# Relative-position attention on one core: band and strip transposes at other places in the step, shift rows turned by VectorE and GpSimd, token slots filled in the last head

### What is the reference?

```python
idx = jnp.clip(r[None, :] - r[:, None], -M, M) + M          # M = 128
rpk, rpv = rel_k[idx], rel_v[idx]
content = jnp.einsum('bhqd,bhkd->bhqk', q, k)
relative = jnp.einsum('bhqd,qkd->bhqk', q, rpk)
w = jax.nn.softmax((content + relative) / jnp.sqrt(hd), axis=-1)
out = jnp.einsum('bhqk,bhkd->bhqd', w, v) + jnp.einsum('bhqk,qkd->bhqd', w, rpv)
...
h = gelu(einsum('td,edh->eth', xf, W1)); y = einsum('eth,ehd->etd', h, W2)
out = einsum('etd,te->td', y, one_hot(argmax(xf @ Wg + bg)))
...
x = x + s * silu(g)
```

### What was edited?

Five things are edited in `attend`. (1) The band transposes of a step move on PE from its end to behind part 2, and ACT copies their result in the same step behind its part 2 instead of at the start of the next step; the strip transposes stay at the end. (2) The four small transposes of the shift rows leave PE; DVE turns the padded `shb` (128 x 4 x 32, bf16) in 32 x 32 blocks with one instruction into `shT`, behind part 3 of the step before the one in which PE did it. (3) ACT's copy of the shift rows leaves too; POOL makes four chained copies, one for each 32 rows of a block, from `shT` into `q_back`, and waits for the last. (4) PE's wait for that copy ahead of the strip transposes goes, as `prow` no longer shares their bank. (5) The 32 indirect DMAs that scatter token numbers into the slot table move from the second double head, one per step, to the last steps of the last one, two per step, and the load of the table to the end of `attend`.

```diff
+        shb = two("shb", [P, CH, 32], BF16)
+        shT = sb("shT", [P, CH, 32], BF16)
-        prow = psmall[0:SHIFTS, NEARW:512].bitcast(BF16)
...
@@ sync
-                    if hb == 2 and off == 2:
-                        sp.wait_ge(slots_filled, 16 * TILES)
-                        sp.dma_start(slots[:, :, :], dram["slots"]...).then_inc(slots_in, 16)
...
                 loop(step)
+                sp.wait_ge(slots_filled, 16 * TILES)
+                sp.dma_start(slots[:, :, :], dram["slots"]...).then_inc(slots_in, 16)
...
@@ gpsimd
+                    q = Step(hb, off - 6)
+                    if off % CH == 2 and q.valid:
+                        pool.wait_ge(rows_tp, q.count(4, q.r + 1))
...
+                        rows = q_back[q.par][ROWS:ALLROWS, q.r * CW:(q.r + 1) * CW].rearrange("p (g b c) -> p b g c", g=CH, b=P // 32)
+                        for b in range(P // 32):
+                            if b > 0:
+                                pool.wait_ge(rows_link, q.count(12, 3 * q.r + b))
+                            ins = nc.gpsimd.tensor_copy(rows[:, b], shT[32 * b:32 * b + SHIFTS, :, :])
+                            ins.then_inc(rows_link if b < P // 32 - 1 else rows_copied, 1)
+                        pool.wait_ge(rows_copied, q.count(4, q.r + 1))
...
-                    if hb == 1 and off < TILES:
-                        if off == 0:
+                    first = 2 * NB + 3
+                    if at_end(hb) and first <= off < first + TILES // 2:
+                        if off == first:
                             pool.wait_ge(slots_set, 16)
...
+                        for k in range(2):
+                            i = 2 * (off - first) + k
+                            pool.indirect_dma_start(out=dram["slots"][:, :], ...).then_inc(slots_filled, 16)
...
@@ tensor
-                        if u == 1 and off % CH == 2 and y.valid:
-                            shift_rows()
                         if u == (2 if w.s == 0 else 1) and w.valid:
                             key_values()
+                        if u == 2 and t.valid:
+                            turn_band()
...
                     if t.valid:
-                        bl = band_blocks(t.s)
-                        pe.wait_ge(band_ready, t.count(16, bl[-1] + 1))
-                        wait(pe, bandT_evac, t.count(16, t.s))
-                        for i in bl:
-                            b = t.s - i + 1
-                            mm = nc.tensor.transpose(pband[...], band[t.par][:, i, b * P:(b + 1) * P], con["ident"][:, :])
-                        mm.then_inc(bandT_mm, 1)
...
-                        if off % CH == 2 and y.valid:
-                            pe.wait_ge(rows_copied, y.count(4, y.r + 1))
                         for b in range(2):
                             mm = nc.tensor.transpose(pnear[...], pwin[t.r % 2][:, t.g, b * P:(b + 1) * P], con["ident"][:, :])
...
@@ vector
+                    def shift_rows():
+                        dve.wait_ge(shift_ready, shifted.count(4, shifted.r + 1))
+                        wait(dve, rows_copied, shifted.count(4, shifted.r))
+                        nc.vector.transpose(shT[...], shb[shifted.r % 2][...]).then_inc(rows_tp, 1)
...
+                        if u == CH - 1 and off % CH == 1 and shifted.valid:
+                            shift_rows()
...
@@ scalar
-                    if w.valid:
-                        near_keys()
...
-                        if u == 1 and off % CH == 2 and shifted.valid:
-                            shift_rows()
+                        if u == 2 and t.valid:
+                            near_keys()
```

More of the change, by code:

```diff
@@ L563, in attend @@
         sh = sb("sh", [P, CH, 2], F32)
-        shb = two("shb", [P, CH, SHIFTS], BF16)
+        shb = two("shb", [P, CH, 32], BF16)
+        shT = sb("shT", [P, CH, 32], BF16)
         rden = sb("rden", [P, NB], F32)
@@ L605, in attend @@
         rows_tp = sem("rows_tp")
+        rows_link = sem("rows_link")
         rows_copied = sem("rows_copied")
@@ L683, in near_columns @@
             return bl[0] * P, (bl[-1] + 1) * P
-        CONSTS = 18
+        CONSTS = 20
         with nc.Block() as block:
@@ L721, in step @@
                         sp.dma_start(dram["x_s"][off * P:(off + 1) * P, 0, :], x_tok[off * P:(off + 1) * P, :]).then_inc(x_copied, 16)
-                    if hb == 2 and off == 2:
-                        sp.wait_ge(slots_filled, 16 * TILES)
-                        sp.dma_start(slots[:, :, :], dram["slots"].rearrange("(t p) k -> p t k", p=P)).then_inc(slots_in, 16)
                     if off % CH != 1:
@@ L778, in _ @@
                 loop(step)
+                sp.wait_ge(slots_filled, 16 * TILES)
+                sp.dma_start(slots[:, :, :], dram["slots"].rearrange("(t p) k -> p t k", p=P)).then_inc(slots_in, 16)
                 sp.wait_ge(x_copied, 16 * TILES)
@@ L788, in _ @@
                     pool.memset(rel_ends[p][:, :, :], 0.0).then_inc(const_set, 1)
+                    pool.memset(shb[p][:, :, :], 0.0).then_inc(const_set, 1)
                     pool.memset(rel[p][:, :, 0:1], 0.0).then_inc(const_set, 1)
@@ L814, in step @@
                 def step(hb, off):
+                    q = Step(hb, off - 6)
+                    if off % CH == 2 and q.valid:
+                        pool.wait_ge(rows_tp, q.count(4, q.r + 1))
+                        if q.r == 0:
+                            wait(pool, st_mm, q.count(64, -64))
+                        left = Step(hb, off - LAG_T - 2)
+                        if left.valid:
+                            pool.wait_ge(left_ready, left.count(16, left.s + 1))
+                        sides = Step(hb, off + LAG_R - 4)
+                        pool.wait_ge(sides_done, sides.count(4, sides.r + 1) if sides.valid else NBH * 4)
+                        if off % NB == 10:
+                            pool.wait_ge(v_built, q.count(1, 1))
+                        if hb == 0:
+                            pool.wait_ge(slots_set, 16)
+                        rows = q_back[q.par][ROWS:ALLROWS, q.r * CW:(q.r + 1) * CW].rearrange("p (g b c) -> p b g c", g=CH, b=P // 32)
[5 more added lines that the diff above has]
+                        pool.wait_ge(rows_copied, q.count(4, q.r + 1))
                     w = Step(hb, off - LAG_T - 1)
@@ L828, in step @@
                         four = slice(4 * y.r, 4 * y.r + 4)
-                        t = shb[y.r % 2][:, :, :].rearrange("p g (k t) -> p g k t", k=2)
+                        t = shb[y.r % 2][:, :, 0:SHIFTS].rearrange("p g (k t) -> p g k t", k=2)
                         pool.wait_ge(rmax_ready, g + 1)
@@ L875, in step @@
                         pool.dma_start(dram["slots"].rearrange("(t p) k -> p t k", p=P), empty[:, :, :]).then_inc(slots_set, 16)
-                    if hb == 1 and off < TILES:
-                        if off == 0:
+                    first = 2 * NB + 3
+                    if at_end(hb) and first <= off < first + TILES // 2:
+                        if off == first:
                             pool.wait_ge(slots_set, 16)
-                        pool.indirect_dma_start(out=dram["slots"][:, :], out_offset=bass.IndirectOffsetOnAxis(ap=pos_i[:, off:off + 1], axis=0),
-                                                in_=tok_i[:, off, :], in_offset=None).then_inc(slots_filled, 16)
+                        for k in range(2):
+                            i = 2 * (off - first) + k
+                            pool.indirect_dma_start(out=dram["slots"][:, :], out_offset=bass.IndirectOffsetOnAxis(ap=pos_i[:, i:i + 1], axis=0),
+                                                    in_=tok_i[:, i, :], in_offset=None).then_inc(slots_filled, 16)
                 loop(step)
@@ L890, in step @@
                     w = Step(hb, off - LAG_T - 1)
-                    y = Step(hb, off - 6)
                     o = Step(hb, off - LAG_O)
                     ended = Step(hb, off - LAG_T - 2)
-                    def shift_rows():
-                        pe.wait_ge(shift_ready, y.count(4, y.r + 1))
-                        wait(pe, rows_copied, y.count(4, y.r))
-                        if w.valid:
[L900 to L903, removed]
                     def turn_back():
@@ L925, in near_values, with turn_band @@
                         return mm
+                    def turn_band():
+                        bl = band_blocks(t.s)
+                        pe.wait_ge(band_ready, t.count(16, bl[-1] + 1))
+                        wait(pe, bandT_evac, t.count(16, t.s))
+                        for i in bl:
+                            b = t.s - i + 1
+                            mm = nc.tensor.transpose(pband[:, (i - t.s + 1) * P:(i - t.s + 2) * P], band[t.par][:, i, b * P:(b + 1) * P], con["ident"][:, :])
+                        mm.then_inc(bandT_mm, 1)
                     def key_values():
@@ L989, in step @@
                     if t.valid:
-                        bl = band_blocks(t.s)
```

(16 more changed lines are left out.)

### What does the profiler show before the change?

One profiled execution on the slowest core, in us unless ns is written; L12 is line 12 of the kernel. 1 busy time (PEld: TensorE's weight loads), 2 busy tenths in 40 slices (PEclk: granted clock), 3 DMA queues, 4 the chain that ended last, 5 costly groups with the idle time before them and its releaser, 6 DMA issues. The chain is left out here.

```text
span 2640.0 us, 47807 instructions
## 1 busy us (share of the span) xinstructions
PE 2420.9 (92%) x15216; PEld 1184.1 (45%) x15216; DVE 1828.1 (69%) x4985; ACT 1749.4 (66%) x4026; POOL 884.5 (34%) x1977
## 2 busy tenths in 40 slices
PE   6838999999999999999999999999999999799998
PEld 3412444444444444444444444444444444567666
DVE  6558777777777777777777777777777774233333
ACT  4514877777777777777777777777777777321121
POOL 1222454333333333333333333333333332133332
PEclk9955999999999999999999999999999999999999
DMA  5668889777777777777777777777777762642221
GB/s 160 176 141 265 244 268 243 235 222 230 233 230 237 225 222 233 234 231 236 232 228 234 231 236 236 231 226 226 233 231 238 227 194 88 244 144 69 66 64 53
DMA packets 351151, 541.00 MB, mean 205 GB/s; under 512 B 30608, under 2 KB 259392, under 8 KB 350912
## 3 DMA queue, kind: packets, MB, share of 16 engines
q1 hardware_dynamic: 336880, 502.76, 61.8%
q0 software_dynamic: 14032, 35.24, 4.5%
HBM read 272.60 MB, written 269.43 MB: 205 GB/s over the span
## 5 line engine op out<-in xcount | busy, mean ns | idle before, releaser
L1073 DVE TENSOR_REDUCE part<-ps 128x1 f32<-128x512 f32 (+3 forms) x2048 | 1189.5, 591 | 457.8 <-PE ps L957 438.8
L1135 ACT ACTIVATE probs_T<-pst 128x512 f32<-128x512 f32 (+3 forms) x2048 | 985.3, 525 | 397.4 <-PE pst L966 390.0
L957 PE MATMUL ps<-k_front,q_front 96*128 96x512 bf16 x2048 | 790.1, 393 | 13.0 <-DVE part L1071 2.5
L915 PE MATMUL pout<-probs_T,v_far 128*32 128x512 f32 (+3 forms) x4864 | 550.8, 533 | 40.4 <-ACT probs_T L1111 31.4
L822 POOL TENSOR_TENSOR left_T<-probs_T,left_mask 128x128 f32<-128x128 f32 x512 | 219.5, 429 | 991.7 <-ACT probs_T L1111 797.4
L957 PEld LDWEIGHTS ps<-k_front,q_front 96*128 96x128 bf16 x2048 | 198.6, 97 | 587.8 <-DVE part L1073 296.8
L966 PE MATMUL pst<-q_back,k_left 102*128 102x512 bf16 (+3 forms) x1024 | 349.7, 343 | 0.7 <-ACT probs_T L1135 0.6
L966 PE MATMUL pst<-q_back,k_right 102*128 102x512 bf16 (+3 forms) x1024 | 348.8, 342 | 0.5
L1148 ACT ACTIVATE band<-band,negm 128x384 f32<-128x384 f32 (+1 forms) x512 | 305.5, 597 | 0.1
L1071 DVE CUSTOM_DVE_ANT_0 band<-ps,band 128x256 f32<-128x256 f32 (+2 forms) x704 | 300.5, 427 | 0.0
L915 PEld LDWEIGHTS pout<-probs_T,v_far 128*32 128x32 f32 x4864 | 174.5, 108 | 237.9 <-issue 211.4
(11 more groups left out here) (160 smaller groups left out, 2112.0 us busy)
## 6 DMA issues: line engine op xcount, KB each, us to landing
rel_scores<-rel SPq DMA_DIRECT2D x128, 1024.0 KB, 7.9
band_probs<-band SPq DMA_DIRECT2D x128, 768.0 KB, 3.9
pwin<-band_probs SPq DMA_DIRECT2D x128, 512.0 KB
band<-rel_scores SPq DMA_DIRECT2D x64, 768.0 KB
band<-rel_scores SPq DMA_DIRECT2D x64, 576.0 KB, 5.2
w<-in_w_dram SPq DMA_DIRECT2D x16, 1024.0 KB, 14.3
band<-rel_scores SPq DMA_DIRECT2D x64, 128.0 KB, 5.7
q_terms<-terms SPq DMA_DIRECT2D x48, 128.0 KB
```

The source lines that it names most:

```text
L915: return nc.tensor.matmul(pout[32 * g:32 * g + 32, c0:c1], values, probs, start=first, stop=False, skip_group_check=True)
L957: nc.tensor.matmul(ps1[u % 2][:, :], q_front[a.par][:, a.s * P:(a.s + 1) * P], k_front[a.par][:, u * CW:(u + 1) * CW], start=True, stop=Tr ...
L1073: ins = nc.vector.tensor_reduce(peak, src, AX_X, ALU.max)
L1135: ins = nc.scalar.activation(probs_T[t.s % 2][:, u * CW + c0:u * CW + c1], pst[u % 2][:, c0:c1], ACT.Exp, scale=SCALE)
```

### How fast was the old version?

| | before |
|---|---|
| median of 3 runs, us | 2635.67 (2635.24 to 2641.53) |
| profiled execution: its time, its span, us | 2641.73, 2640.0 |
| PE busy us, share | 2420.9, 92% |
| DVE | 1828.1, 69% |
| ACT | 1749.4, 66% |
| POOL | 884.5, 34% |

### What did the forecast say?

The prediction took a cycle of PE and DVE through the two front score banks to set the attention step. Its sum: 2636 - 70 (shift rows) + 30 (moved band transposes) + 6 (late slots) = 2602 us, range 2572 to 2645.

### Faster or slower?

Run time went down by 3.0%.

The kernel after takes 2557.93 us (median; 2555.62 to 2558.89) against 2635.48 us: a ratio of 0.9699, 95% interval 0.9682 to 0.9716, or 77.6 us less. The stated range began at 2572.

What follows compares the result with a forecast made beforehand.

Steps and rivals of the forecast that it cites:

- TensorE and VectorE wait for each other through the two score banks: Attention stage: a cycle of PE and DVE through the two front score banks sets the step, 3.49 us ordinarily.
- the 0.47 us: Attention front scores: PE's next part 1, at 1310.03, was said to have waited 0.47 us for DVE's reductions.
- the transposes at the end of a step: PE's transposes at 1308.91 and 1309.24 were said to lie in its wait and cost nothing.
- the shift rows cost 0.55 us in 128 steps, 70 us: Between part 1 and key_values on PE: shift-row steps take 4.04 us, 0.55 longer, 128 times; removing them saves 70 us.
- hide entirely: DVE's block transpose should fit its 0.60 us idle; POOL, 34% busy, has some steps' time for its four copies.
- this cycle of TensorE and VectorE alone sets every ordinary step, at 3.49 us: Attention steps: the PE and DVE cycle gives 3.49 us per ordinary step; the sum has no term for ACT's earlier copy.
- the moved band transposes cost 0.06 us a step, 30 us: Between parts 2 and 3 on PE: they delay part 3 by 0.33 us, mostly hidden; estimated 0.06 us, 512 times, 30 us.
- the late slots cost 6 us: End of attend: the slot table's load, 11.4 us to land, follows the last scatter; some 6 us exposed.
- The stated way to slower, 2704 us: Moved transposes delay part 3's reduction or ACT's exponential by 0.33 us in 400 steps, 132 us; called unlikely, slower overall 0.14.

### Why the prediction failed: a wait that lay outside the two steps it read

**The main cause.** The change took 77.6 us off 2635.5 us, and two gains make it up, of which the prediction had one. (1) The shift rows leave TensorE: with these and the late slots alone the kernel took 2574.4 us, and with the late slots alone 2646.4 us, so the shift rows are worth 72 us. (2) ScalarE (ACT) copies the transposed band in the same step instead of behind the band exponential at the start of the next, and the matmuls with the values (`key_values`), which read this copy, no longer wait for it: with this one move alone the kernel before took 2588.5 us, 48 us less, and beside the shift rows and late slots, with the band transposes left at the end of the step, it is worth 67.5 us (2574.4 to 2506.9 us). Against them stand the band transposes, now between TensorE's parts 2 and 3 of the scores (of 0 to 3), 51 us (2506.9 us with them at the end of the step and the copy behind part 3, 2557.9 us as in the change), and the slots, 10.5 us (2635.9 to 2646.4). 10.5 - 72 - 67.5 + 51 is -78: these are differences along one chain of kernels, so that they add up by construction, and a part is worth something else in another order (the copy 48 us alone, 67.5 beside the shift rows, 134 with the moved transposes). The forecast, 2602 us, was 44 us too slow: it lacked a gain of 67.5, and had 21 too little for the transposes, 4.5 too little for the slots and 2 too little for the shift rows' gain, so that its misses partly cancelled.

**That TensorE and VectorE wait for each other through the two score banks.** Right for the steps that were read: part 1 waits for VectorE's reductions, and VectorE for part 2; weight loads of the scores wait for VectorE in all kernels of this study. But the 0.47 us that the prediction took for TensorE's wait ahead of part 1 is idle time of its weight loads. By the starts of matmuls the wait is about 0.13: the transposed scores before it started at 1309.68 and part 1 at 1310.03, 0.35 apart, where two such matmuls in a row stand 0.22 apart without a wait (1309.46 and 1309.68). In step 4 of a head there was none: part 1 came 0.28 behind part 0, with 0.22 for part 0 and a short matmul between. So the transposes at the end of a step are not shown to cost nothing in every step.

```profile
1309.46 0.38 PE L957 MATMUL ps<-k_front,q_front 96*128 96x512 bf16 x1
...
1309.68 0.38 PE L966 MATMUL pst<-q_back,k_right 102*128 102x512 bf16 x1
...
1310.03 0.39 PE L957 MATMUL ps<-k_front,q_front 96*128 96x512 bf16 x1
```

**That the shift rows cost 0.55 us in 128 steps, 70 us.** Right: 72 us, 2.25 us per head of 16 steps in the four steps that have them. The other twelve steps took 43.25 us per head before and 43.23 with the shift rows on VectorE and GpSimd, so that the transpose (0.30 us) and the four copies (1.3 us) hide entirely, as forecast.

**That this cycle of TensorE and VectorE alone sets every ordinary step, at 3.49 us, so that ACT's earlier copy has no term in the sum. This is the step that failed.** The copy gained 67.5 us. The prediction read an ordinary step of 3.49 us and one with shift rows of 4.04 us and let them stand for all 512 and 128. They were steps 13 and 14 of a head's 16, where `key_values` follows the relative scores on TensorE by 0.20 us but for the shift rows. In steps 4 to 11 it stood 0.30 to 0.61 us behind them in steps without shift rows, since it also reads the copied band, and ACT's copy queued behind two exponentials. `key_values` lies between part 1 and part 2, on the very cycle that the prediction described, so that each such wait lengthened the step. The profile before said so: the group of `key_values` had 40.4 us of idle time, 31.4 of them put down to that copy, and 402 matmuls of front scores in the 400 us from 1200 on, four to a step, give 3.98 us a step. From what was read it would be about 3.8: 3.49, a quarter of 0.55, and a sixteenth of the 3.2 us by which the longest step (step 2, 7.26 us, in which the matmuls that close a head also stand) exceeds 4.04.

```profile
L957 PE MATMUL ps<-k_front,q_front 96*128 96x512 bf16 x402 | 151.9, 384 | 1.2
```

**That the moved band transposes cost 0.06 us a step, 30 us.** Mis-sized: 51 us, 0.10 a step, and for the same reason, one step read for all. In step 13, from which the figure came, it was 0.06 (3.495 us with the transposes at the end, 3.558 with them behind part 2), but in step 3 of a head 0.28 and in step 7 0.33 (3.52 and 3.85), where TensorE's relative scores waited 0.27 for VectorE's last operation on an earlier head. The 51 us hold the copy's place behind part 2 in place of part 3 as well; that it costs nothing is read from the starts, not from a run.

**That the late slots cost 6 us.** Mis-sized: 10.5 us. 5 us of it lie between the two stages (5.79 us from the last operation of the attention to the first transfer of the experts, in place of 0.71), and some 3 in the last steps of the attention (68.8 us in place of 65.5 from the last front step on); why these take longer was only argued, and the rest stays open.

**The stated way to slower, 2704 us, if the transposes delay ACT's exponential by their whole 0.33 us.** The change did not take it. A cost of nearly this size came with the transposes moved and the copy left at the start of the next step: 2692.0 us, 118 more than with the transposes at the end of the step and the copy just as late (2574.4). It came another way than forecast, so that the two figures agree in part by chance. The exponential of part 3, the band exponential, the copy and `key_values` then follow each other on one chain through the step, and the earlier copy takes 134 us off it. The study's own expectation for that kernel, 2595 to 2620 us, missed this too: it took the cost of the transposes to be the same in either place of the copy.

### What carries over to other kernels?

A loop with a period of many steps is read over the whole period: multiply a step only after the sum of the steps agrees with the time of the stage. On a cycle between two engines, look at every operand of every instruction on it; a short copy that a third engine does late in its order can set the cycle, and here moving that copy ahead of the band exponential gained 48 us in six of 16 steps and cost nothing in the others. A piece of work that lies in a wait of its engine is free only where it lies, and when it is moved, what a third engine does behind it moves too.

### What did the runs show of the hardware?

VectorE's transpose of 128 x 128 bf16 in 32 x 32 blocks took 302 ns (median of 128). The Trainium skill, "VectorE: DVE Perf Modes", section "The three transpose paths", gives 311 ns for it and says that only the blocks are turned, not the whole square; the trace agrees, and the four copies of GpSimd (288 ns each for 6 x 128 bf16) are what puts the blocks together here.

TensorE's busy share was 92% before, 94% after and 95% in the fastest kernel of the study, with 2640.0, 2555.4 and 2506.4 us of span: 5% of the time could still be taken out at 92% busy. The Trainium skill, "Perfetto Trace Analysis", section "Identifying the Most-Contended Engine", says that matmul busy time is not a good measure of how close a kernel is to the roofline; by these rows it did not tell here what was left to gain.
